# Order within a step of a convolution and attention kernel: 12 of 18 convolution taps at the end of their own frames' step, the scatter last, the attention's transposes ahead of the local product

**Profiler page.** How to read it: one execution, slowest core, us unless ns; L and a number is a source line. 1 busy time by engine, 2 the same in 40 slices (tenths; PEclk the granted TensorE clock), 3 DMA queues, 4 the chain that set the end, 5 groups by cost and what they waited for, 6 DMA issues and landing times.

```text
span 4099.8 us, 61262 instructions
## 1 busy us (share of the span) xinstructions
PE 3335.9 (81%) x13160; PEld 1649.5 (40%) x13160; DVE 2740.0 (67%) x3996; ACT 1586.8 (39%) x2291; POOL 1808.8 (44%) x4691
## 2 busy tenths in 40 slices
PE   6778888887878978888888888888789788888876
PEld 3333434444434434434444344443344344344333
DVE  4767677667676776677676776766767766776654
ACT  3434334334433434334343343343334343443430
POOL 3436254453434535254362544535345352543612
PEclk9989999999999989999899999999999899998988
DMA  4123243342333433234332433423334332343225
GB/s 130 67 76 122 84 142 111 111 142 90 124 110 103 142 111 126 91 131 134 118 118 89 142 107 115 142 81 133 110 103 142 111 119 98 130 135 114 91 87 188
DMA packets 233681, 473.64 MB, mean 116 GB/s; under 512 B 18752, under 2 KB 215680, under 8 KB 216640
## 3 DMA queue, kind: packets, MB, share of 16 engines
q1 hardware_dynamic: 233280, 469.23, 34.4%
HBM read 314.25 MB, written 154.93 MB: 114 GB/s over the span
## 4 chain that ended last, share of the span: by engine, by line
PE 32%; issue 22%; DVE 15%; POOLq 14%; POOL 11%; ACT 3%; DMA 1%; DVEq 1%; SPq 0%; ACTq 0%
POOLq L1007 12%; PE PS L480 5%; PE PS L445 4%; PE PS L491 4%; PE PS L398 3%; POOL G L1024 3%; POOL FU L1040 3%; DVE CVB L1192 3%; PE PS L482 3%; PE PS L421 2%; POOL SQ L990 2%; PE PS L412 2%; DVE TV L1176 2%; PE PS L406 2%; PE PS L449 2%
## 5 line engine op out<-in xcount | busy, mean ns | idle before, releaser
L1040 POOL TENSOR_TENSOR FU<-FU,Z 128x2 f32 x2048 | 686.4, 375 | 474.6 <-issue 438.8
L1024 POOL COPY G<-PD 128x2 f32 x2048 | 383.2, 245 | 775.3 <-issue 775.3
L445 PE MATMUL PS<-FU,W 128*128 128x392 f32 x1536 | 594.8, 522 | 84.5 <-DVE SQ L1199 28.3
L1192 DVE SCALAR_TENSOR_TENSOR CVB<-PHB,VA,CVB 128x826 f32<-128x826 f32 x512 | 609.6, 1191 | 1.9
L398 PE MATMUL PS<-XA,WD 128*128 128x392 f32 x1536 | 550.9, 508 | 25.0 <-issue 24.1
L1228 DVE SCALAR_TENSOR_TENSOR XC<-PS,VP,XC 128x784 f32<-128x784 f32 x384 | 389.6, 1028 | 197.1 <-PE PS L449 169.7
L990 POOL TENSOR_TENSOR SQ<-SQ 64x392 f32<-64x392 f32 x256 | 282.0, 1102 | 351.1 <-ACT SQ L811 285.2
L445 PEld LDWEIGHTS PS<-FU,W 128*128 128x128 f32 x1536 | 286.0, 199 | 353.3 <-issue 86.2
L480 PE MATMUL PS<-TV,W1P 128*128 128x392 f32 x768 | 326.0, 550 | 113.0 <-ACT TV L815 86.3
L421 PE MATMUL PS<-GL,W 128*128 128x392 f32 x256 | 159.4, 767 | 301.2 <-ACT GL L840 301.2
L398 PEld LDWEIGHTS PS<-XA,WD 128*128 128x128 f32 x1536 | 295.2, 196 | 269.1 <-issue 84.2
(11 more groups left out here) (199 smaller groups left out, 4745.9 us busy)
## 6 DMA issues: line engine op xcount, KB each, us to landing
XA<-xp SPq DMA_DIRECT2D x128, 1176.0 KB, 6.7
XC<-xp SPq DMA_DIRECT2D x384, 392.0 KB, 3.5
out<-XC SPq DMA_DIRECT2D x384, 392.0 KB, 3.7
W<-w SPq DMA_DIRECT2D x1, 1056.0 KB, 6.1
W<-w SPq DMA_DIRECT2D x2, 528.0 KB, 8.7
XA<-xcls SPq DMA_DIRECT2D x1, 768.0 KB, 6.5
outcls<-XA SPq DMA_DIRECT2D x1, 768.0 KB, 3.3
WD<-wdown SPq DMA_DIRECT2D x1, 576.0 KB, 4.0
```

The lines of the kernel that those rows point to most:

```text
L445: mm(PS[:, bank + p, 0:PT], UP[:, 0, 128 * m:128 * m + 128], FU[:, par(k), p, :], start=True, stop=False)
L1024: last = nc.gpsimd.tensor_copy(G[:, :, col:col + 1], src[:, :, ds(token + f * HW, 1)])
L1040: last = tt(at, at, Z[:, :, col:col + 1], ALU.add)
L1192: tap = stt(out=dst, in0=src, scalar=LDW[:, h, k:k + 1], in1=dst, op0=ALU.mult, op1=ALU.add)
```

**Starting point.**

- median of 3 runs: 4107.07 us (4096.9 to 4112.48)
- the profiled execution: 4101.56 us, its span 4099.8 us
- PE, busy: 3335.9 us (81%)
- DVE, busy: 2740.0 us (67%)
- POOL, busy: 1808.8 us (44%)
- ACT, busy: 1586.8 us (39%)
- POOL L1040, scatter, 2048 instructions: 686.4 us busy, 474.6 us idle before them
- POOL L1024, gather, 2048 instructions: 383.2 us busy, 775.3 us idle before them
- granted clock, mean: 0.919

**Computes.**

```python
ph = jnp.einsum('btnc,ac->btna', patch, down_w) + down_b
delta = concatenate([zeros, ph[:, 1:] - ph[:, :-1]], axis=1)
loc = conv3x3_depthwise(ph, ldw_w)                       # 9 taps
local = _ln(jnp.einsum('bchw,dc->bdhw', _gelu(loc), lpw_w))
tr = einsum(_gelu(conv_time_depthwise(delta, tdw_w)), tpw_w)   # 3 taps
transition = _ln(_gelu(tr @ tmlp_w1.T + tmlp_b1) @ tmlp_w2.T + tmlp_b2)
sal = jnp.abs(delta).mean(-1)
_, idx = lax.top_k(sal, 8)
anchor = (ph + delta)[bi, ti, idx]
att = softmax(q @ k.T / sqrt(dh)); out = (att @ v) @ attn_out_w.T + attn_out_b
anchor_tok = out @ aproj_w.T + aproj_b
anchor_map = _ln(zeros_like(ph).at[bi, ti, idx].add(anchor_tok))
g = _gelu(concat[|delta|.mean, anchor_tok.mean] @ gate_w1.T + gate_b1) @ gate_w2.T + gate_b2
fused = gw0 * local + gw1 * transition + gw2 * anchor_map        # gw = softmax(g)
patch_out = patch + fused @ up_w.T + up_b
```

**Modification.** Only the order of instructions and the places of some waits change; no work is added or taken away.

- VectorE: `EARLY = 12` of the 18 taps of a step's frames run at the end of that step; the other six come first in the next (in the chain step, between the parts of the attention). The norm of the local branch moves ahead of the delta, residuals move back.
- GpSimd: the scatter moves from the front (or, in the second step of a clip, the middle) of the step to its end, behind the second sum of squares.
- TensorE, in the chain step: the transposes go ahead of the local product, the rest of the attention and gates moves forward too.
- ScalarE: the gelu of the convolution goes ahead of the small projection's copy; in the chain step the gates' functions go ahead of the transition's.

```diff
--- before.py
+++ after.py
@@ -654,38 +654,37 @@
                     pe.wait_ge(scattered, number(*k) + 1)
                     pe.wait_ge(newton_a, 2 * q - 2)
                     up_one(0)
+                turn(c)
                 local_whole(n, with_a)
                 local_rows(n)
                 local_columns(n)
-                turn(c)
+                mix(c)
                 if with_ups:
                     pe.wait_ge(resid, KC * number(*k) + (KC + 1))
                     up_one(1)
-                mix(c)
+                attn_out(c)
                 if with_ups:
                     pe.wait_ge(resid, KC * number(*k) + (KC + 2))
                 else:
                     pe.wait_ge(newton_a, 2 * q - 2)
                 hidden(n, 0, 4)
-                attn_out(c)
+                anchors(c)
                 if with_a:
                     salience(q)
                 pe.wait_ge(h_ready, KH * n + 1)
                 hidden(n, 1, 4)
-                trans_whole(n, 0)
-                anchors(c)
+                mean_gate1(c)
                 pe.wait_ge(h_ready, KH * n + 2)
                 hidden(n, 2, 4)
-                trans_whole(n, 1)
-                mean_gate1(c)
-                if with_ups:
-                    pe.wait_ge(h_ready, KH * n + 3)
-                    up_one(2)
-                trans_whole(n, 2)
-                trans_columns(n)
+                trans_whole(n, 0)
                 gate2(c)
                 pe.wait_ge(chain_act, after("act", c, "square"))
                 anchor_var(c)
+                trans_whole(n, 1)
+                trans_whole(n, 2)
+                if with_ups:
+                    up_one(2)
+                trans_columns(n)
                 if with_ups:
                     pe.wait_ge(resid, KC * number(*k) + (KC + 3))
                     up_one(3)
@@ -748,12 +747,14 @@
             last.then_inc(setup_act, 1)
             act.wait_ge(setup_dve, 9)
 
-            def take_ph(q, j):
-                act.wait_ge(delta_ready, 2 * q)
-                for p in range(2):
-                    act.wait_ge(down_done, 3 * q + (p + 1))
-                    run(grid(PHB, big_at(j & 1) + p * 2 * FP, 2), flat(PS[:, p, 0:PT]), ACT.Identity,
-                        bias=vec("down_b")[:, 0, :]).then_inc(ph_ready, 1)
+            def take_big(q, j, p):
+                if p == 0:
+                    act.wait_ge(delta_ready, 2 * q)
+                act.wait_ge(down_done, 3 * q + (p + 1))
+                run(grid(PHB, big_at(j & 1) + p * 2 * FP, 2), flat(PS[:, p, 0:PT]), ACT.Identity,
+                    bias=vec("down_b")[:, 0, :]).then_inc(ph_ready, 1)
+
+            def take_small(q, j):
                 act.wait_ge(down_done, 3 * q + 3)
                 run(grid(PHS, small_at(j & 1), 2), flat(PS[:, 2, 0:PT]), ACT.Identity,
                     bias=vec("down_b")[:, 1, :]).then_inc(ph_ready, 1)
@@ -894,10 +895,12 @@
                     rsqrts(q - 2, 0, 4)
                     rsqrts(q - 2, 1, 6)
                     gelu_table()
-                take_ph(q, j)
-                take_halo(q, j)
+                take_big(q, j, 0)
+                take_big(q, j, 1)
                 if with_local:
                     conv_gelus(n)
+                take_small(q, j)
+                take_halo(q, j)
                 copy_deltas(q, j)
                 take_abs(q, b, j)
                 if with_local:
@@ -913,11 +916,15 @@
                 q, c = number(b, 0), b - 1
                 n = q - 1
                 rsqrts(q - 2, 0, 4)
+                if with_a:
+                    take_big(q, 0, 0)
                 attn_exp(c)
+                if with_a:
+                    take_big(q, 0, 1)
                 rsqrts(q - 2, 1, 4)
                 gelu_table()
                 if with_a:
-                    take_ph(q, 0)
+                    take_small(q, 0)
                     take_halo(q, 0)
                 take_values(c)
                 conv_gelus(n)
@@ -929,14 +936,15 @@
                 take_local(n, QB - 1)
                 tconv_gelu_of(n)
                 square_local(n, QB - 1)
-                for m in range(KH):
-                    hidden_gelu(n, m, 4)
+                hidden_gelu(n, 0, 4)
+                hidden_gelu(n, 1, 4)
                 anchor_squares(c)
                 gate_gelu(c)
+                hidden_gelu(n, 2, 4)
+                gate_exp(c)
+                anchor_rsqrt(c)
                 take_transition(n, QB - 1)
                 square_transition(n, QB - 1)
-                gate_exp(c)
-                anchor_rsqrt(c)
                 act.wait_ge(chain_dve, after("dve", c, "const2"))
                 weigh(q - QB, 0)
 
@@ -1042,16 +1050,9 @@
 
             def step(b, j, with_stats=True, with_fuse=True, with_local=True):
                 q = number(b, j)
-                if with_fuse and j > 1:
-                    pool.wait_ge(sq_summed, 2 * q - 2)
-                    scatter(*back(b, j, 4))
                 if with_stats:
                     norm_transition(q - 2, back(b, j, 2)[1])
                 sum_abs(q)
-                if with_fuse and j == 1:
-                    pool.wait_ge(abs_summed, q + 1)
-                    scatter(*back(b, j, 4))
-                    pool.wait_ge(scattered, q - 3)
                 if with_local:
                     sum_squares(q - 1, 0)
                     pool.wait_ge(sq_summed, 2 * q - 1)
@@ -1061,6 +1062,9 @@
                 if with_local:
                     pool.wait_ge(gathered, q + 1)
                     sum_squares(q - 1, 1)
+                if with_fuse:
+                    pool.wait_ge(sq_summed, 2 * q)
+                    scatter(*back(b, j, 4))
 
             def chain_step(b, with_a=True):
                 q = number(b, 0)
@@ -1346,42 +1350,41 @@
                 link(tt(Z[:], XCN[:], AY.unsqueeze(1).to_broadcast(both), ALU.mult), c, "znorm")
                 link(tt(Z[:], Z[:], GG[:, 4:6].unsqueeze(2).to_broadcast(both), ALU.mult), c, "z")
 
+
+            EARLY = 12
+
             def step(b, j, with_stats=True, with_ups=True, with_local=True):
                 q = number(b, j)
                 n, at = q - 1, j - 1
                 k = back(b, j, 5)
+                if with_local:
+                    conv_taps_of(n, at, EARLY, 18)
                 if with_ups:
                     fuse(q - QB, j)
-                if with_local:
-                    conv_taps_of(n, at, 0, 10)
                 if with_stats:
                     newton(q - 2, 0, 4)
                     newton(q - 2, 1, 6)
-                if with_local:
-                    conv_taps_of(n, at, 10, 18)
+                    norm_local(q - 2, back(b, j, 2)[1])
+                delta(q, j)
                 if with_ups:
                     residual(k, 0)
-                delta(q, j)
+                if with_local:
+                    tconv(n, at, 0)
                 if with_ups:
                     residual(k, 1)
                 if with_local:
-                    tconv(n, at, 0)
                     tconv(n, at, 1)
+                    tconv(n, at, 2)
+                anchor_source(q, j)
                 if with_ups:
                     residual(k, 2)
-                if with_local:
-                    tconv(n, at, 2)
-                if with_ups:
                     residual(k, 3)
-                anchor_source(q, j)
                 topk(q)
                 if with_ups:
                     residual(k, 4)
                     residual(k, 5)
-                if with_stats:
-                    norm_local(q - 2, back(b, j, 2)[1])
-                if with_ups:
                     frame_sums(number(*k), k[1])
+                conv_taps_of(q, j, 0, EARLY)
 
             def chain_step(b, with_ups=True, with_a=True):
                 q, c = number(b, 0), b - 1
@@ -1393,42 +1396,43 @@
                         residual(k, m, bank)
 
                 clip_delta(c)
-                conv_taps_of(n, at, 0, 3)
+                conv_taps_of(n, at, EARLY, 14)
                 take_heads(c)
-                conv_taps_of(n, at, 3, 6)
+                conv_taps_of(n, at, 14, 16)
                 newton(q - 2, 0, 4)
                 softmax_top(c)
-                conv_taps_of(n, at, 6, 9)
+                conv_taps_of(n, at, 16, 18)
                 softmax_end(c)
                 newton(q - 2, 1, 4)
-                conv_taps_of(n, at, 9, 18)
-                add(0)
                 if with_a:
                     delta(q, 0)
+                add(0)
                 take_turned(c)
+                norm_local(q - 2, 2)
                 tconv(n, at, 0, with_a)
+                take_mixed(c)
+                tconv(n, at, 1, with_a)
+                tconv(n, at, 2, with_a)
                 add(1)
-                tconv(n, at, 1, with_a)
-                take_mixed(c)
-                tconv(n, at, 2, with_a)
                 take_projected(c, CA, A1, "out_b", "out")
                 if with_a:
                     anchor_source(q, 0)
```

(7 more changed lines are left out.)

**Outcome.** The kernel now needs 4.1% less time.

The changed kernel takes 3936.34 us (median of 4 runs, 3930.37 to 3943.82) against 4107.28 us: ratio 0.9588, 95% interval 0.9576 to 0.9601, 171 us less. Both profiled executions issue the same 13160 products.

A forecast was written before the change was run, and what follows sets the result against it. TensorE, busy 81% of the span, was held by ordered waits: 547 us removed less 330 added, 217 net, plus a few us of salience, gave about 3880 us. Predicted 3885 us, range 3780 to 4000.

The forecast's parts named there:

- The wait for the convolution's gelu goes: TensorE's wait for the spatial convolution's gelu, 301.2 us, should go: 12 taps done in VectorE's idle time, six first in step.
- The wait for GpSimd's sums goes as the scatter moves, that for the temporal gelu nearly, by the attention step's order: TensorE's 159.8 us wait for GpSimd's sums of squares should go; its 86.3 us for the temporal gelu shrink to nearly nothing.
- The three waits: TensorE's waits for the convolution's gelu, GpSimd's sums and the temporal gelu: together 547.3 us, 36 in each of 15 clips.
- The scatter last makes the next up-projection wait some 330 us: Up-projection waits for GpSimd's scatter: some 9 us in third and fourth steps, 4 in chain step; 330 us in 15 clips.
- Nothing else waits: The net, 547 less 330 or 217 us, counted no new TensorE wait besides the up-projection's for the scatter.
- A few us more from the salience: Salience waits that the earlier deltas end would give a few us more beyond the 217 us net.
- A loop of 56 to 58 us: A step: 33.5 us from up-projection to next first product, 4.8 to the sum, 18 to 20 for the scatter.
- Early taps and gather slow each other, and the scatter too,: Taps beside GpSimd's gather: gather and scatter each take 5 us more in three steps per clip, 450 us; about 4150 us.

**Why the prediction was right, and where its steps missed.**

**The main cause of the 171 us is the 12 convolution taps done at the end of their own step.** Put alone into the kernel before, with no other order changed, they gave 3938.06 us against 4104.46 (ratio 0.9594); the whole change gave 3936.34 against 4107.28 (0.9588). TensorE's wait for the convolution's gelu fell with them from 301.2 to 102.1 us, and the step that holds the attention from 81.0 to 72.4 us, 8.6 of the 9.7 us that each clip gained. With all taps back in the next step's part of the changed kernel, which alters VectorE's order only in the attention step, the kernel took 4027.11 us, 91 more. The other parts, added in turn, came to about nothing together: the scatter at the end of the step brought 39 us, the attention step's order with ScalarE's another 27, and VectorE's new order in the three other steps cost 64.

- *The wait for the convolution's gelu goes.* Right in size, 301.2 to 6.1 us, but the early taps alone took it to 102.1. The rest went with VectorE's new order in the three steps without attention: with that order put back, early taps kept, the local product waited 95.0 us for the copy of the halo right behind the gelu, and 5.9 for the gelu. It gained nothing there: the first short step (the one behind the attention step) took 56.6 us with the new order and 56.7 with the old. The forecast's reason, that 12 taps are done while VectorE is idle, holds in three of four steps. At the end of the attention step VectorE is busy with the gates, and the early taps begin only after the next step's first product (1910.36 us in the changed kernel's trace):

```profile
1910.47 0.55 DVE L1239 TENSOR_REDUCE FSS<-FU 128x392 f32 x1
1910.94 0.65 DVE L1193 TENSOR_SCALAR CVB<-PHB,VA 128x826 f32<-128x826 f32 x1
...
1926.48 1.03 DVE L1220 SCALAR_TENSOR_TENSOR FU<-NRM,GG,FU 128x784 f32<-128x784 f32 x1
...
1929.91 1.03 DVE L1203 SCALAR_TENSOR_TENSOR SQ<-PS,EPSC,SQ 128x784 f32<-128x784 f32 x1
```

  All 18 taps then stand ahead of the fusing and of the variance's correction, and TensorE waits for that instead (3.78 us at 1929.04). The first short step got no shorter: 55.0 to 56.6 us.
- *The wait for GpSimd's sums goes as the scatter moves, that for the temporal gelu nearly, by the attention step's order.* Right in mechanism: beside the early taps in the kernel before, the scatter's move took the first from 200.6 to 7.9 us, and the attention step's order with ScalarE's the second from 89.7 to 52.4. Too large in size: in the changed kernel they fell from 159.8 to 57.5 and from 86.3 to 53.1 us. The three waits fell by 431 us; 7.3 us of new waits of the same local product, for a copy of the halo, leave 423 us, where 547 were forecast. The sums are late since the gather is slowed by the taps beside it; with VectorE's old order in the three steps the wait for them was 2.2 us.
- *The scatter last makes the next up-projection wait some 330 us.* The mechanism was right, and the up-projection follows the scatter within 0.2 us; the size was off. The wait rose by 157 us, 24.0 to 180.6. It was 5.84 and 4.02 us in the second and third short step of the clip looked at, where 9 were forecast, and in the attention step TensorE waited 1.6 us for VectorE rather than 4 for the scatter. The scatter ended 22.6 us into the step, not 24.8: behind the sum it took 15.3 us instead of 20.0, in a stretch where VectorE ran no taps.
- *Nothing else waits.* Missed, in the other direction: the up-projection's waits for VectorE's residuals and for the variance's correction rose by 69 us (19.0 to 88.0) and by 38 (28.3 to 66.7). Together, 157 + 69 + 38 less 423 is a gain of 159 us, and smaller waits make up the rest. The time lay inside the range because a gain forecast 124 us too large met a wait forecast 173 us too large, less 107 us of waits not forecast. That these errors cancelled is luck.
- *A few us more from the salience.* It came, with 21 us: TensorE's wait for the sums of absolute values fell from 38.2 to 17.3 us.
- *A loop of 56 to 58 us.* Right as a sum: from the up-projection of the second short step to that of the third it took 56.1 us (1988.80 to 2044.94). Of its terms, 33.4 us to the next first product were forecast as 33.5; the sum of squares ended 7.4 us after it, not 4.8, and the scatter and the start of the up-projection took 15.4 us more, not 18 to 20, so two errors cancelled. The scatter is what closes the loop: with the early taps alone the third short step took 48.0 us, and with the scatter put last as well 54.1.
- *Early taps and gather slow each other, and the scatter too,* the strongest way to a slower kernel. The gather alone was slowed. One copy took 412 ns on average instead of 245, and the gather took 15.4 and 16.2 us on average from first to last copy in two of the four steps, 11.9 in the others. The larger tap went from 1191 to 1077 ns on average and one addition of the scatter from 375 to 293. Early taps need not cost this: alone in the kernel before they took the mean copy to 299 ns, and the gathers kept to 11.9 to 12.6 us on average in each of the four.

  The traces show what this was worth. With VectorE's order in the three steps put back and the taps kept early, the kernel took 3872.5 us, 64 less. In the second and third short step the second sum of squares then ended 4.8 us after the first product, and the up-projection started 20.3 and 20.2 us after it; in the changed kernel these are 7.3 and 7.4, and 22.8 in both (means over the clips). Behind the up-projection the steps took as long, 33.1 us against 33.1, or longer, 33.7 against 33.0. So the 2.5 and 1.9 us by which these steps differ, 62 us in 14 clips, came through the late sum and the scatter behind it. The residuals' wait fell from 88.0 to 36.7 us as well, but their place shows in no step's length.

**What to carry to other kernels.**

Work that its inputs allow early and that ends a chain of waits belongs in the idle stretch of its engine; ask of each step whether that stretch is there, as one of four had none. On an engine that works through one list, moving work from the start of a step to the end of the one before changes nothing by itself; what counts is what it now stands ahead of. Before work is moved to the end of a step, write down who reads it next and how far into the next step: the scatter gained 9.6 us in one step and gave 6.1 back in the next. And orders on engines that wait for each other are matched sets: one changed alone says little of its worth, so add parts to the kernel before one at a time as well as taking them from the kernel after.

**What was not expected of the hardware.**

**Beside VectorE's taps, GpSimd gets through one small copy per tap.** Undisturbed, eight copies take 1.03 us, and 32 with the register loads between the frames take 11.9 us from first to last, as in the kernel before:

```profile
2105.26 0.19 POOL L1024 COPY G<-PD 128x2 f32 x1 [3.08 <-issue]
...
2116.15 1.03 POOL L1024 COPY G<-PD 128x2 f32 x8 [2.44 <-issue]
```

In the changed kernel 32 copies took 15.27 us (from 2012.12 us). VectorE ran taps end to end until 2024.23 us. In that time GpSimd finished 16 copies, and all but the first lasted either 1.05 or 0.62 us, as long as the tap beside them; the other 16 took 3.2 us. The taps kept their 1.07 and 0.64 us. The view of the gather's line in the changed kernel (shortest, median and longest copy in ns):

```profile
L1032 POOL COPY G<-PD x2048: 180/188/10147, 51.8 to 3754.7; 128x2 f32 x187
```

Most copies are as fast as ever. Those between 0.5 and 1.6 us, 691 of 2048, hold 566 of the 844 us of all copies. Only two are longer, 9.9 and 10.1 us, each while VectorE ran 14 tap instructions end to end; why these two did not get their turn is not shown. The Trainium skill, page "SBUF — State Buffer", section "Who interferes with whom", says that a VectorE instruction with two inputs in SBUF contends with a GpSimd instruction that reads SBUF, and that the one that issues first gets the shared port for its whole length. Each tap reads two SBUF tiles, and each copy reads one; by that rule, the trace agrees, with copies of 0.62 and 1.05 us beside taps of 0.64 and 1.07 and a mean copy of 412 ns against 245.

**A wait of a few microseconds also cost a slower product behind it.** Windows of the changed kernel around one wait for the scatter (stretch, us, PE busy, PE clock, DMA share, GB/s):

```profile
1978.80:1982.90 4.10, 4.10 (x25) 1.00 0.00 2
1982.90:1988.80 5.90, 0.06 (x3) 0.81 0.81 306
1988.80:1993.90 5.10, 5.10 (x9) 0.55 0.28 118
1993.90:1998.50 4.60, 4.60 (x19) 1.00 0.25 90
```

After 5.8 us without a product the granted clock was 0.55, close to the lower of the two levels (1.2 of 2.4 GHz), and the eight products of the up-projection took 5.17 us. In the kernel before, at a clock of 1.00, eight such took 2.90 us. So this wait cost 8.1 us rather than 5.8. Over the span the mean such product rose from 522 to 572 ns, 64 us of busy time in all, while others, that had stood behind the old waits, became faster, the local product from 767 to 529 ns: PE's busy time as a whole moved by 5 us.
